# Neighbour projection ahead of the aggregation, an expert stage of transposed inner activations, two result tables

## What was changed

`middle` now multiplies the normalised rows by the neighbour weights before it writes `ztab`, so that `aggregate` sums projected rows and `spread` only scales them by the degree. `spread` no longer writes x to `otab`; its groups are of 4, 7, 7 and 7 tiles with three row buffers, where they were of 6, 8, 8 and 3 with two. Shares of the second choice are written negative. In `experts` the up matmul has the weights as its stationary operand (copied for each tile by VectorE to a fixed place) and gives the inner activations already transposed, in 4 parts of 128 columns; ScalarE adds the bias within the gelu. Results go by plain scatter, first choices to one half of `otab` and second choices to the other, with no wait for the scatter before. At the end both halves are loaded, x is added and the second half subtracted, by chunks, and the chunks are stored.

```diff
 # middle: the projection of the rows of ztab
...
+        zw, zT, psZ = gain, [xs[:, j, :, :].rearrange("p r d -> p (r d)") for j in range(2)], [psT, psC]
...
-                for g, (a, b) in enumerate(Z_GROUPS):
-                    if g < Z_ACT:
-                        sp.wait_ge(z_act, g + 1)
-                    else:
-                        sp.wait_ge(z_dve, g - Z_ACT + 1)
-                    sp.dma_start(z_rows[:, 2 * a:2 * b, :], acc[:, 2 * a:2 * b, 0:D]).then_inc(z_stored, 16)
+                for a, b in Z_GROUPS:
+                    sp.wait_ge(zw_ready, b)
+                    sp.dma_start(z_rows[:, 2 * a:2 * b, :], zw[:, 2 * a:2 * b, :]).then_inc(z_stored, 16)
...
+                def z_turned(p):
+                    act.wait_ge(zT_full, p + 1)
+                    if p >= 2:
+                        act.wait_ge(zw_full, p - 1)
+                    nc.scalar.activation(zT[p % 2], psZ[p % 2][:, :], ACT.Identity).then_inc(zT_ready, 1)
+
+                def z_weighted(p):
+                    act.wait_ge(zw_full, p + 1)
+                    nc.scalar.activation(pair(zw, p).rearrange("p t d -> p (t d)"), psU[p % 2][:, :], ACT.Identity).then_inc(zw_ready, 1)
...
-                        z_rows(2)
                     if i + 1 < NP:
                         results(i)
+                for p in range(NP):
+                    if p == Z_GROUPS[1][0]:
+                        z_rows(2)
+                    z_turned(p)
+                    if p > 0:
+                        z_weighted(p - 1)
+                z_weighted(NP - 1)
...
+                def z_transposes(p):
+                    g = next(k for k, (a, b) in enumerate(Z_GROUPS) if a <= p < b)
+                    if g < Z_ACT:
+                        pe.wait_ge(z_act, g + 1)
+                    else:
+                        pe.wait_ge(z_dve, g - Z_ACT + 1)
+                    if p >= 2:
+                        pe.wait_ge(zT_ready, p - 1)
+                    for c in range(C):
+                        for r in range(2):
+                            last = nc.tensor.transpose(psZ[p % 2][:, (2 * c + r) * P:(2 * c + r + 1) * P],
+                                                       acc[:, 2 * p + r, c * P:(c + 1) * P], K.ident[:, :])
+                    last.then_inc(zT_full, 1)
+
+                def z_weighted(p):
+                    pe.wait_ge(zT_ready, p + 1)
+                    if p >= 2:
+                        pe.wait_ge(zw_ready, p - 1)
+                    for r in range(2):
+                        for c in range(C):
+                            last = nc.tensor.matmul(psU[p % 2][:, r * D:(r + 1) * D], zT[p % 2][:, (2 * c + r) * P:(2 * c + r + 1) * P],
+                                                    K.wneigh[:, c, :], start=(c == 0), stop=(c == C - 1))
+                    last.then_inc(zw_full, 1)
+                pe.wait_ge(wneigh_in, 16)
+                for p in range(NP):
+                    z_transposes(p)
+                    if p > 0:
+                        z_weighted(p - 1)
+                z_weighted(NP - 1)
...
 # spread: no projection, three row buffers, other groups
...
-    GROUPS = [(0, 6), (6, 14), (14, 22), (22, TN)]
-    GMAX, HEAD = 8, 3
+    GROUPS = [(0, 4), (4, 11), (11, 18), (18, TN)]
+    GMAX, NX = 7, 3
...
-                o_rows = otab.rearrange("(t p) d -> p t d", p=P)
-                for a, b in GROUPS:
-                    sp.wait_ge(x_done, b)
-                    sp.dma_start(o_rows[:, a:b, :], X[:, a:b, :]).then_inc(o_stored, 16)
-                sp.wait_ge(o_stored, 16 * NG)
...
-                        dve.wait_ge(g_full, t + 1)
-                        nc.vector.scalar_tensor_tensor(G[:, t, :], psG[t % 3][:, 0:D], rdeg[:, t:t + 1], G[:, t, :], ALU.mult, ALU.add).then_inc(g_ready, 1)
+                        nc.vector.scalar_tensor_tensor(G[:, t, :], K.agg[:, t, :], rdeg[:, t:t + 1], G[:, t, :], ALU.mult, ALU.add).then_inc(g_ready, 1)
...
-                    nc.vector.tensor_tensor(xs[:, g % 2, 0:n, D + 1:SW], left[:, 0:n, :], eq[:, 0:n, :], ALU.add)
+                    nc.vector.tensor_tensor(xs[:, g % NX, 0:n, D + 1:SW], left[:, 0:n, :], eq[:, 0:n, :], ALU.subtract)
...
-                        a, b = GROUPS[g + 1]
-                        cut = min(a + HEAD, b)
-                        combined(list(range(a, cut)))
+                        combined(list(range(*GROUPS[g + 1])))
+                        normalised(g + 1)
                     routed(g)
-                    if g + 1 < NG:
-                        if cut < b:
-                            combined(list(range(cut, b)))
-                        normalised(g + 1)
...
-                transposes(0)
+                logits(0)
                 for g in range(NG):
-                    neighbours(SEGMENTS[3 * g])
-                    neighbours(SEGMENTS[3 * g + 1])
-                    logits(g)
-                    neighbours(SEGMENTS[3 * g + 2])
+                    if g + 1 < NG:
+                        logits(g + 1)
                     ranks(g)
...
 # experts
...
+        w_now = sb("w_now", [P, 2, C, FF1])
...
+                halves = [otab[k * HALF:k * HALF + T * P, :].rearrange("(t p) d -> p t d", p=P) for k in range(2)]
+                for c, (a, b) in enumerate(CHUNKS):
+                    sp.dma_start(A[:, a:b, :], halves[0][:, a:b, :]).then_inc(parts_in[c], 16)
+                    sp.dma_start(B[:, a:b, :], halves[1][:, a:b, :]).then_inc(parts_in[c], 16)
+                rest = N - FULL * P
+                sp.dma_start(A[0:rest, FULL, :], halves[0][0:rest, FULL, :]).then_inc(parts_in[-1], 16)
+                sp.dma_start(B[0:rest, FULL, :], halves[1][0:rest, FULL, :]).then_inc(parts_in[-1], 16)
+                out_rows = out[0:FULL * P, :].rearrange("(t p) d -> p t d", p=P)
+                for c, (a, b) in enumerate(CHUNKS):
+                    sp.wait_ge(out_ready, c + 1)
+                    sp.dma_start(out_rows[:, a:b, :], A[:, a:b, :]).then_inc(stored, 16)
...
                 for j in range(ST):
                     pool.wait_ge(y_ready, j + 1)
-                    if j > 0:
-                        pool.wait_ge(added, 16 * j)
                     nc.gpsimd.indirect_dma_start(
-                        out=otab, out_offset=bass.IndirectOffsetOnAxis(ap=rows[:, j % RX, D:D + 1].bitcast(u32), axis=0),
-                        in_=y[:, j % RY, :], in_offset=None, compute_op=ALU.add).then_inc(added, 16)
+                        out=otab, out_offset=bass.IndirectOffsetOnAxis(ap=target[:, j % RY:j % RY + 1].bitcast(u32), axis=0),
+                        in_=y[:, j % RY, :], in_offset=None).then_inc(collected[j % RY], 16)
...
-                def add_b1(j, e):
-                    dve.wait_ge(u_full, j + 1)
-                    nc.vector.tensor_tensor(pre[:, j % 2, :].unsqueeze(1), psU[j % 2][:, :].unsqueeze(1), b1[:, bass.ds(e, 1), :], ALU.add).then_inc(pre_ready, 1)
+                def weights(j, e):
+
+                    if j >= 2:
+                        dve.wait_ge(u_full, j - 1)
+                    nc.vector.tensor_copy(w_now[:, j % 2, :, :].unsqueeze(1), w1[:, bass.ds(e, 1), :, :]).then_inc(w_ready, 1)
...
                     for h in range(R):
                         j = R * i + h
-                        dve.wait_ge(hT_full, j + 1)
-                        nc.vector.tensor_copy(hT[:, j % 2, :], psH[:, :]).then_inc(hT_ready, 1)
-                        if j + 1 < ST:
-                            add_b1(j + 1, e[h + 1])
+                        if j + 2 < ST:
+                            weights(j + 2, e[h + 2])
+                        share = rows[:, j % RX, D + 1:SW][:, bass.ds(e[h], 1)]
+                        dve.wait_ge(rows_in[j % RX], 16 * (j // RX + 1))
+                        if j >= RY:
+                            dve.wait_ge(collected[j % RY], 16 * (j // RY))
+                        at, token = slice(j % RY, j % RY + 1), rows[:, j % RX, D:D + 1].bitcast(i32)
+                        nc.vector.tensor_scalar(second_choice[:, at], share, 0.0, float(HALF), ALU.is_le, ALU.mult)
+                        nc.vector.tensor_scalar(unused[:, at], token, T * P, float(j % RY * P), ALU.is_ge, ALU.mult).then_inc(choice_set, 1)
+                        dve.wait_ge(choice_set, j + 1)
+                        nc.vector.scalar_tensor_tensor(target[:, at], second_choice[:, at], unused[:, at], token, ALU.add, ALU.add)
                         dve.wait_ge(o_full, j + 1)
-                        if j >= RY:
-                            dve.wait_ge(added, 16 * (j - RY + 1))
                         nc.vector.tensor_tensor(y[:, j % RY, :].unsqueeze(1), psO[j % 2][:, 0:D].unsqueeze(1), b2[:, bass.ds(e[h], 1), :], ALU.add).then_inc(y_set, 1)
                         dve.wait_ge(y_set, j + 1)
-                        share = rows[:, j % RX, D + 1:SW]
-                        nc.vector.tensor_scalar(y[:, j % RY, :], y[:, j % RY, :], share[:, bass.ds(e[h], 1)], None, ALU.mult).then_inc(y_ready, 1)
```

(161 more changed lines are left out.)

57 lines of the change are left out of this document (25 added, 32 removed).

## The computation

```python
# x: 3125 x 256, src/dst: 50000 edges; xn = layernorm(x) at each place
# layer 1, after a first layer of graph attention, linear attention and a gated feed-forward
def gnn(x, W_self, W_neigh, b, src, dst):
    agg = segment_sum(x[src], dst, n)
    deg = segment_sum(1, dst, n)
    return relu(x @ W_self + (agg / maximum(deg, 1)[:, None]) @ W_neigh + b)

def ffn(x, gamma, beta, Wr, br, W1, b1, W2, b2):      # 8 experts, 256 -> 512 -> 256
    xn = normalised(x) * gamma + beta
    top_vals, top_idx = top_k(xn @ Wr + br, 2)
    w_full = one_hot_sum(softmax(top_vals), top_idx)  # 8 shares, two of them not zero
    y = 0
    for e in range(8):
        h = gelu(xn @ W1[e] + b1[e])
        y = y + (h @ W2[e] + b2[e]) * w_full[..., e, None]
    return y

x = x + gnn(xn, ...) + mix(xn, ...)
x = x + ffn(x, ...)
```

## Baseline

| what | value |
|---|---|
| median of three executions | 1879.08 us |
| the profiled execution's own time | 1871.75 us |
| its span in the trace | 1870.0 us |
| TensorE matmul busy | 1409.4 us (75%) |
| VectorE busy | 1103.8 us (59%) |
| GpSimd busy | 972.3 us (52%) |
| ScalarE busy | 921.9 us (49%) |
| DMA moved, mean rate | 222.67 MB, 119 GB/s |
| busiest slice of the page | 307 GB/s |
| stretch 1440 to 1480 us | 303 GB/s |
| `aggregate` | 916 to 1443 us |
| `spread` | 1446 to 1586 us |
| `experts`, first row load to last scatter landed | 1587.6 to 1857.6 us |

### One profiled run, no edit

The page is one execution under the profiler, slowest core; times in us unless marked ns, Lnnn a source line. Parts: engine busy times, 40 slices in busy tenths (PEclk is TensorE's granted clock), DMA queues, the critical chain, the costliest instruction groups (busy, mean ns, idle before and its releaser), DMA issues. The chain is left out here.

```text
span 1870.0 us, 22491 instructions
## 1 busy us (share of the span) xinstructions
PE 1409.4 (75%) x5784; PEld 1031.6 (55%) x5784; DVE 1103.8 (59%) x3163; ACT 921.9 (49%) x2173; POOL 972.3 (52%) x967
## 2 busy tenths in 40 slices
PE   4988788878878838999576766766754672999992
PEld 3645555555555527888455555544543562666661
DVE  4458889888888889667633333344443643455441
ACT  1557778777767736654444444344333341333330
POOL 2376777777777400000277777777775144233332
PEclk9998988888788779999788888898787765899997
DMA  3644444454444230000455555555554822333334
GB/s 116 150 130 127 144 147 138 145 147 135 140 132 134 83 130 1 1 38 1 163 163 159 154 162 160 152 163 160 153 162 119 307 90 68 57 61 60 58 61 91
DMA packets 128682, 222.67 MB, mean 119 GB/s; under 512 B 25377, under 2 KB 90149, under 8 KB 128109
## 3 DMA queue, kind: packets, MB, share of 16 engines
q0 software_dynamic: 50656, 125.37, 25.9%
q1 hardware_dynamic: 77900, 95.86, 15.8%
HBM read 168.44 MB, written 55.90 MB: 120 GB/s over the span
## 5 line engine op out<-in xcount | busy, mean ns | idle before, releaser
L147 POOL DMA_INDIRECT ag_rows<-ztab,src_s x416 | 393.7, 946 | 406.6 <-POOLq L485 280.1
L598 POOL DMA_INDIRECT ga_rows<-htab,src_s x416 | 431.5, 1037 | 187.7 <-issue 117.0
L318 PE MATMUL ag_psA<-ag_rows,ag_hot 128*128 128x256 f32 x832 | 260.0, 467 | 184.8 <-issue 116.1
L166 DVE TENSOR_TENSOR second<-second,ag_psA 128x256 f32 x416 | 175.2, 421 | 300.7 <-PE ag_psA L318 221.8
L318 PEld LDWEIGHTS ag_psA<-ag_rows,ag_hot 128*128 128x128 f32 x832 | 186.0, 233 | 247.1 <-issue 167.6
L1315 PE MATMUL ga_bank<-ga_rows,second 128*128 128x273 f32 x832 | 283.7, 477 | 2.7 <-DVE acc L815 2.4
L237 ACT ACTIVATE ag_off<-iota,base 128x128 f32<-128x128 f32 x416 | 132.6, 389 | 258.7 <-PE ag_psA L318 249.5
L1315 PEld LDWEIGHTS ga_bank<-ga_rows,second 128*128 128x128 f32 x832 | 176.5, 231 | 50.2 <-DVE acc L815 8.9
L815 DVE TENSOR_TENSOR acc<-acc,ga_bank 128x273 f32 x416 | 177.7, 427 | 34.9 <-PE ga_bank L1315 21.3
L383 POOL DMA_INDIRECT otab<-ex_y,ex_rows x56 | 87.4, 1561 | 188.3 <-DMA otab<-ex_y,ex_rows 151.6
L419 ACT ACTIVATE ex_xT<-ex_psX,ex_beta,ex_gamma 128x128 f32<-128x128 f32 x112 | 45.1, 453 | 187.8 <-PE ex_psX L441 187.8
(11 more groups left out here) (446 smaller groups left out, 2398.2 us busy)
## 6 DMA issues: line engine op xcount, KB each, us to landing
stab<-ag_blank SPq DMA_DIRECT2D x40, 662.5 KB
ga_rel<-dtab SPq DMA_DIRECT2D x26, 512.0 KB, 4.3
w<-in_f_W SPq DMA_DIRECT2D x2, 4096.0 KB, 19.7
ex_rows<-stab SPq DMA_DIRECT2D x56, 132.5 KB, 2.1
ga_rows<-htab,src_s POOLq DMA_INDIRECT x416
second<-ctab SPq DMA_DIRECT2D x208, 32.0 KB
ag_rows<-ztab,src_s POOLq DMA_INDIRECT x416, 2.8
htab<-acc SPq DMA_DIRECT2D x2, 1716.0 KB, 7.3
```

Of the source, the lines that this page charges most:

```text
L147: nc.gpsimd.indirect_dma_start(out=rows[:, st % R, k, :], out_offset=None, in_=ztab, in_offset=bass.IndirectOffsetOnAxis(ap=K.src_s[:, st ...
L166: nc.vector.tensor_tensor(K.agg[:, bass.ds(n, 1), :], K.agg[:, bass.ds(n, 1), :], psA[a % G][:, 0:D].unsqueeze(1), ALU.add).then_inc(added, 1)
L318: nc.tensor.matmul(psA[j][:, 0:D], hot[:, st % 2, j, :], rows[:, st % R, j, :], start=True, stop=True).then_inc(acc_full, 1)
L598: nc.gpsimd.indirect_dma_start(out=rows[:, b % U, k, 0:TW], out_offset=None, in_=htab, in_offset=bass.IndirectOffsetOnAxis(ap=K.src_s[:, b ...
```

## Timing with the edit

The kernel now needs 1.0% less time.

The kernel takes 1857.47 us (median of four executions, 1856.16 to 1862.77) against 1878.86 us before: 21 us less, ratio 0.9899 with a 95% interval of 0.9877 to 0.9922. The direction was forecast, the size was not: 9 us had been predicted (1870 us; the sum of the terms itself gives 8).

The account below looks back on a forecast made before the run. The accumulating scatter chain (4.47 us a tile) ended last in the expert stage, ahead of TensorE's 4.11. Terms -46 +28 -11 +21 = -8 us gave 1871 us; predicted 1870 us, range 1855 to 1888.

Parts of the forecast that it names:

- The tile time: Expert stage: without four transposes (0.44 us) and the serial scatter chain, a tile takes about 3.7 us.
- The way to slower: Expert stage: weight loads of the 128-column up passes not hidden, 27 us in all, giving 1898 us; slower by over 0.2%: 0.21.
- the 0.03 us of the forecast: Expert stage: extra time of each of 16 up passes if weight loads are not hidden, 0.5 us a tile.
- Its premise: TensorE: six identity transposes hide their weight loads at 128 columns, so the 16 up passes' loads should hide too.
- -46 +28 -11 +21 = -8 us: Whole kernel: expert stage, seam, routing stage and tail changes summed, giving 1871 us.
- expert stage, row load to last landing: Expert stage: 224 us against 270, from 203 us of tiles, 17 us of filling and 4 us of last landing.
- seam before the gathers: Before the aggregation: 13 pairs of about 2.2 us each, with nothing to hide under, 28 us more.
- routing stage: Routing stage: first slots 5 us sooner, groups 27 us apart instead of 33, last group 14 scatters; 11 us less.
- aggregation: Aggregation stage: goes by GpSimd's issue and stays unchanged.
- tail: End of kernel: 9.6 MB at 303 to 307 GB/s plus last chunk's latency and sums, about 33 us; 21 us more.
- The 203 us of the 55 steps: Expert stage: 55 tiles from the first result, at about 3.7 us each, take 203 us.
- The filling before the first result: Expert stage: filling stays at the same 17 us.

## Looking back

### Why the prediction had the direction right and the size wrong

**The main cause.** The change is faster because the expert stage lost two limits at once. Before, TensorE needed 4.1 us for each of 56 tiles and the accumulating scatters, one after the other, 4.54 us. With the two tables and their plain scatters alone the tiles took 4.09 us and the kernel 6.5 us less than before; with the transposed activations alone they took 4.58 us and the kernel 4 us more, which is no measurable difference; with both they took 3.69 us and the kernel 32 us less, at 1843.8 against 1875.9 us. The projection ahead of the aggregation is a loss on balance: alone it made the kernel 11 us slower, 1887.1 us. The two halves' medians, -32 and +11 us against a common median of 1875.9 us, add up to -21 us, as the whole measured against its own 1878.9 us (against 1875.9 us it is -18 us, and the interval of the whole is 15 to 23 us).

**The tile time (predicted 3.7 us): right.** It measured 3.69 us on average. So was its reason, that the expert stage follows the slower of TensorE and the scatter chain.

**The way to slower (weight loads of 128-column passes not hidden, 27 us): did not happen.** The 16 passes held TensorE for 1.79 us where 4 wide ones with the same columns had held it for 1.72, so 0.07 us a tile or 4 us in all, at a granted clock of 1.00. That is 0.004 us a pass; the 0.03 us of the forecast was the author's estimate, and no run shows it. Its premise is in the trace of before: the four transposes of the earlier trace rows that began at 1643.94 us gave way to the next matmul at 1644.38, and the two below to the next at 1646.32, 0.11 us each, half of a 256-column pass, so their weight loads added nothing. The loads of the 16 passes kept up in the same way, at 0.11 us a pass; their own records overlap and are 0.19 us each, so they do not show the time of one load. The 4 wide passes of the kernel before, and what followed them 1.72 us later:

```profile
1644.38 1.88 PE L447 MATMUL ex_psU<-w,ex_xT 128*128 x4
...
1646.10 0.38 PE L441 MATMUL ex_psX<-ident,ex_rows 128*128 128x128 f32 x2
...
1646.32 1.89 PE L467 MATMUL ex_psO<-w,ex_hT 128*128 x8
```

**The step that failed is the sum, "-46 +28 -11 +21 = -8 us".** It adds what the expert stage, the seam before the gathers, the routing stage and the tail would change. Three of its four terms missed in the same direction, by 8 us together, and the traces of before and after differ by 15.6 us:

| term | predicted | measured in the traces |
|---|---|---|
| expert stage, row load to last landing | -46 | -50.3 |
| seam before the gathers | +28 | +25.5 |
| routing stage | -11 | -12.2 |
| aggregation | 0 | -0.2 |
| tail | +21 | +21.6 |

- The expert stage is the largest miss. The 203 us of the 55 steps were exact. The last plain scatter landed after 2.4 us, where the sum had kept 4. The filling before the first result was kept at 17 us and measured 14.2. That this is the work of the change is not shown: the same expert stage took 16.2 us to its first result in the full change with the last 53 rows of the tail cut in two, and the expert stage of before took 14.8 us in the kernel with the projection alone. What went with it is TensorE's granted clock. It rose from 0.50 to 1.00 some 12 us after the first row load in the trace before and 7 us after it with the projection alone, 8 us in the full change and 13 us with the 53 rows split; in each, TensorE had stood idle for 24.3 to 38.5 us before the stage. The second up matmul of the same expert stage, in the trace before and with the projection alone:

```profile
1598.10 2.84 PE L447 MATMUL ex_psU<-w,ex_xT 128*128 x4
...
1610.92 1.88 PE L448 MATMUL ex_psU<-w,ex_xT 128*128 x4
```

- At the seam the 13 pairs came every 2.17 us, as computed, but took 30.6 us in all (906.55 to 937.16 us), mainly because ScalarE was still normalising rows and TensorE waited for it:

```profile
914.70 3.05 ACT L1803 ACTIVATE acc<-X,mi_zshift,mi_rz 128x256 f32<-128x256 f32 x6
...
918.27 1.99 PE L1928 MATMUL mi_psU<-ends,mi_xs 128*128 128x256 f32 x8 [1.51 <-ACT mi_xs L1809]
```

  Against this, 5.1 us passed from the last matmul to the first gather where 9.4 us had passed before, because the last pair's normalisation and most stores now run beside the matmuls. Counted from the start of the last down matmuls (900.15 us before, 899.54 us after), the seam is 26.1 us longer, not 28; the other 0.6 us of the 25.5 lie ahead of it.
- In the routing stage the forecast steps held: the first slots came 6 us sooner (5 said), the groups 26.4 us apart (27 said). So did the aggregation's: GpSimd issued a gather every 1.25 us before and after, and the stage took 529.0 and 528.7 us.
- The old stages were read from one trace, and that trace was short in two of them. The routing stage of before took 145.5 us in the kernel with the transposed activations alone, and 143.5 and 145.6 us in two more that leave out only its stores of x, not 141.9, and the 55 accumulating scatters took 253.6 us in one other, not 249.6. With the means of all traces that share a stage, the change adds up to -17.5 us: seam +26.4, aggregation -0.1, routing stage -14.7, filling -0.9, 55 steps -48.6, last scatter's issue to the end +20.4.

**The tail (33 us): the total was right, its making wrong.** It took 34.0 us. The transfers ran at 375 to 386 GB/s (stretches of 4 us from 1824 to 1844 us), not at the 303 to 307 that the profile before showed for other stretches, and all but a remainder was over after 27 us. The next 6 us ran at 24 GB/s, a sixteenth: about 150 KB, where the three transfers of 53 rows each come to 163 KB. With the last 53 rows cut into 48 and 5 the tail took 28.6 us. Two errors of 5 to 6 us had cancelled, so the right total was luck.

**What stays open.** The medians differ by 21.4 us (interval 15 to 23), the two traces by 15.6. The profiled execution of the kernel before took 1871.75 us, 7 us under its median, and the means over the traces, at -17.5 us, explain a part of that. The rest is within the spread of executions: in seven traces with the same instructions ahead of it, the last down matmul of the first layer began at 895.1 to 905.9 us. What makes the first layer, the routing stage and the chain of scatters vary was not tried, nor what makes the granted clock rise early or late in the expert stage. Nor was it tried how much of the routing stage's gain comes from the new groups and the third row buffer, and how much from the missing projection.

### What to carry to other kernels

Where two chains run side by side in a stage, find the time of one step of each: taking away the slower gains only the distance to the other (0.45 us a tile here), taking away the faster gains nothing, and both together give more than the sum of the parts (32 us less, where one alone gave 6.5 us and the other none). Work moved from a stage where engines wait for each other to a seam where everything waits for it costs its full length: about 26 us at the seam bought 12 to 15 us later (with new groups of tiles), although the same matmuls were only moved. When terms are summed, read each old stage from more than one trace, price the last landing of the new stage anew, and look at the last microseconds of a tail for a rate that is a sixteenth of the full one.

### What the runs showed of the hardware

- **With transfers of 53 rows the end ran at a sixteenth of the rate.** The tail of the full change has three of them (163 KB). After 385 GB/s at a DMA share of 1.09, its last 6 us of transfers ran at 24 GB/s and 0.07, one engine's part of 16; as 48 and 5 rows the rate stayed at 385 GB/s until 2.4 us before the end, and the tail took 28.6 us instead of 34.0. Other numbers of rows were not tried.
- **A copy of 1024 elements took as long as one of 512.** The weight copy from SBUF to SBUF took 688 ns for 128x1024 float32 in the full change; before, the copy from PSUM took 685 ns for 128x512. What makes the difference was not tried.
- **GpSimd's scatters were longer beside that copy, by where in them it fell.** The two, on the timeline of the full change:

```profile
1618.30 0.69 DVE L412 COPY ex_w_now<-w 128x1024 f32 x1
...
1618.66 1.17 POOL L400 DMA_INDIRECT otab<-ex_y,ex_target  x1 [2.56 <-DVE ex_y L434]
```

A scatter that began within the copy took 1.16 to 1.18 us in 39 of 40 cases, and 1.38 in one; the last three of the kernel, with no copy left, and all of those with the two tables alone, where no such copy runs, took 0.97 to 0.98. But overlap alone does not lengthen one. With the transposed activations alone, the copy came 1.02 us into the first of these two accumulating scatters and 0.31 us into the second:

```profile
1701.82 1.80 POOL L386 DMA_INDIRECT otab<-ex_y,ex_rows  x1 [3.00 <-DMA otab<-ex_y,ex_rows]
1702.84 0.69 DVE L398 COPY ex_w_now<-w 128x1024 f32 x1 [0.63 <-issue]
...
1706.49 1.56 POOL L386 DMA_INDIRECT otab<-ex_y,ex_rows  x1 [2.88 <-DMA otab<-ex_y,ex_rows]
1706.80 0.69 DVE L398 COPY ex_w_now<-w 128x1024 f32 x1
```

So 0.20 to 0.24 us were lost in some places, and nothing at all where the copy lay wholly within the first 1.0 us of the second scatter. No run here isolated the cause. In the full change it cost no time, as GpSimd waited about 2.6 us for each result.
- **Plain scatters were cheaper than accumulating ones.** With no copy beside them, GpSimd took 0.97 us to issue one (two tables alone) instead of 1.56 (before), and the last of the full change landed 2.4 us after its issue began, where the accumulating ones mostly took 3.7 to 3.8 us.
